# Attention's row maxima: turned first and split out of PSUM, against split in SBUF and turned

**Profiler page.** The page is one execution under the profiler, slowest core; times in us unless marked ns, Lnnn a source line. Parts: engine busy times, 40 slices in busy tenths (PEclk is TensorE's granted clock), DMA queues, the critical chain, the costliest instruction groups (busy, mean ns, idle before and its releaser), DMA issues. The chain is left out here.

```text
span 3834.3 us, 50413 instructions
## 1 busy us (share of the span) xinstructions
PE 3452.5 (90%) x18396; PEld 1994.4 (52%) x18396; DVE 2188.9 (57%) x4525; ACT 1686.6 (44%) x3092; POOL 2162.6 (56%) x1523
## 2 busy tenths in 40 slices
PE   6989995999999999999999999999996888877996
PEld 5777874544444444444444444444442666653442
DVE  3222222866666766666666666676670466663544
ACT  2101110356556555655555655655654122224553
POOL 2333433366666666666666666666665546542676
PEclk9999998799999999999999999999998889898998
DMA  4343334201101110110110210110101455438662
GB/s 149 100 131 103 106 107 128 89 15 57 45 21 49 45 43 26 45 46 24 48 48 24 53 43 18 57 45 21 49 18 41 141 205 171 171 118 210 156 157 82
DMA packets 183799, 307.19 MB, mean 80 GB/s; under 512 B 47104, under 2 KB 55680, under 8 KB 181888
## 3 DMA queue, kind: packets, MB, share of 16 engines
q1 hardware_dynamic: 171904, 266.20, 24.0%
q0 software_dynamic: 11648, 37.76, 3.0%
HBM read 188.57 MB, written 114.29 MB: 79 GB/s over the span
## 5 line engine op out<-in xcount | busy, mean ns | idle before, releaser
L516 ACT ACTIVATE probs<-ps_s 128x512 f32<-128x512 f32 (+3 forms) x2560 | 1226.0, 534 | 852.0 <-PE ps_s L667 830.0
L575 POOL TENSOR_TENSOR pairs<-probs 128x1024 f32<-128x1024 f32 (+2 forms) x640 | 1227.8, 1938 | 646.4 <-ACT probs L516 646.4
L602 DVE TENSOR_REDUCE part_max<-ps_m 128x1 f32<-128x512 f32 x1536 | 960.0, 683 | 262.4 <-PE ps_m L657 258.8
L657 PE MATMUL ps_m<-k_st,q_st 96*128 96x512 f32 (+3 forms) x2560 | 962.2, 406 | 91.3 <-DVE part_max L602 54.3
L667 PE MATMUL ps_s<-q_st,k_st 98*128 98x512 f32 (+3 forms) x2560 | 995.6, 404 | 16.7 <-ACT probs L516 12.1
L667 PEld LDWEIGHTS ps_s<-q_st,k_st 98*128 98x128 f32 x2560 | 484.0, 191 | 547.2 <-issue 282.7
L598 DVE CUSTOM_DVE_ANT_0 scratch<-ps_m,causal 128x128 f32<-128x128 f32 (+3 forms) x1024 | 463.7, 488 | 405.4 <-PE ps_m L657 400.6
L657 PEld LDWEIGHTS ps_m<-k_st,q_st 96*128 96x128 f32 x2560 | 496.1, 194 | 362.9 <-DVE part_max L602 205.6
L678 PE MATMUL ps_o<-probs,v_st 128*32 128x512 f32 (+3 forms) x5120 | 614.8, 553 | 0.5 <-POOL probs L559 0.5
L262 PE MATMUL ps_qk<-x_hi,w_hi 128*128 128x512 f32 x640 | 258.8, 404 | 84.7 <-DVE prod L235 60.6
L689 PE MATMUL ps_l<-pairs,ones 128*32 128x512 f32 (+1 forms) x2560 | 312.2, 560 | 0.9 <-POOL pairs L575 0.9
(11 more groups left out here) (92 smaller groups left out, 3521.4 us busy)
## 6 DMA issues: line engine op xcount, KB each, us to landing
qk_halves<-halves SPq DMA_DIRECT2D x160, 256.0 KB
q_st<-qk_halves SPq DMA_DIRECT2D x64, 512.0 KB, 4.9
x_in<-x_chunks SPq DMA_DIRECT2D x9, 2048.0 KB, 9.9
q_st<-qk_halves SPq DMA_DIRECT2D x64, 256.0 KB, 3.6
att_o<-o_sb SPq DMA_DIRECT2D x64, 256.0 KB, 2.5
x_hi<-x_high SPq DMA_DIRECT2D x32, 512.0 KB, 4.9
x_lo<-z SPq DMA_DIRECT2D x32, 512.0 KB, 4.0
t_st<-x_hi SPq DMA_DIRECT2D x32, 512.0 KB, 11.7
```

The costliest lines, as they stand in the source:

```text
L516: act.activation(probs[:, x % RING, j, off:CH], ps_s[:, n % SB, off:CH], ACT.Exp, scale=HD ** -0.5).then_inc(exp_done, 1)
L575: pool.tensor_tensor(pairs[:, x // 2 % 2, heads, off:CH], probs[:, (x - 1) % RING, heads, off:CH], probs[:, x % RING, heads, off:CH], ALU. ...
L602: dve.tensor_reduce(part_max[:, j, t, g:g + 1], ps_m[:, bank, 0:w], AX.X, ALU.max).then_inc(m_used, 1)
L657: pe.matmul(ps_m[:, bank, 0:w], q_st[0:ROWS, c, j, t % TPC * P:(t % TPC + 1) * P], k_st[0:ROWS, p % 2, g * CH:g * CH + w], start=True, sto ...
```

**Old kernel.**

- Median of 3 runs: 3809.82 us (3804.61 to 3814.55)
- Profiled execution's own time, and its span: 3836.06 us, 3834.3 us
- Busy: PE, DVE, ACT, POOL: 90%, 57%, 44%, 56%
- L602 DVE reduction of a unit, 128 x 512: x1536, 683 ns
- L575 POOL sums of pairs (`pairs`<-`probs`): x640, 1938 ns
- L516 ACT exponential: x2560, 534 ns
- L657 PE units of the first pass: x2560, 962.2 us busy, 91.3 us idle before, 54.3 of it until L602
- Mean granted TensorE clock: 0.947

**Computes.**

```python
qkv = x @ w_qkv.T + b_qkv
q, k = apply_rope(q, 0), apply_rope(k, 0)
scores = einsum('bhqd,bhkd->bhqk', q, repeat(k, GROUP)) / sqrt(HEAD_DIM)
attn = softmax(where(causal, scores, -1e20))
x = layernorm(x + einsum('bhqk,bhkd->bhqd', attn, v) @ w_o.T + b_o)
x = layernorm(x + ffn(x[:, perm]))   # per head: up, exact gelu, down
```

**Change tried.**

`finish` keeps only the reduction to `neg_max`. The transpose takes `neg_max` itself (16 columns in place of 32). The "rows" unit rounds the turned rows out of PSUM into the first part, then subtracts that part from the same PSUM rows into the second. The two parts lie beside each other on 16 partitions, and the two DMA loads read them there. Semaphores are renamed to fit.

```diff
-        max_halves = sb("max_halves", [P, 2, GRP, TPC], F32R)
-        max_rows = sb("max_rows", [2 * GRP * TPC, P], F32R)
+        max_rows = sb("max_rows", [GRP * TPC, 2, P], F32R)
...
                 for half in range(2):
-                    first = half * GRP * TPC
...
-                                 max_rows[first:first + GRP * TPC, :].bitcast(F32)).then_inc(rows_loaded, DMA)
+                                 max_rows[:, half, :].bitcast(F32)).then_inc(rows_loaded, DMA)
...
-                dve.tensor_reduce(neg_max[:, :, :], part_max[:, :, c * TPC:(c + 1) * TPC, :], AX.X, ALU.max, negate=True).then_inc(max_step, 1)
-                dve.wait_ge(max_step, done + 1)
-                dve.tensor_copy(max_halves[:, 0, :, :], neg_max[:, :, :]).then_inc(max_step, 1)
-                dve.wait_ge(max_step, done + 2)
-                dve.tensor_tensor(max_halves[:, 1, :, :], neg_max[:, :, :], max_halves[:, 0, :, :].bitcast(F32),
-                                  ALU.subtract).then_inc(max_step, 1)
+                dve.tensor_reduce(neg_max[:, :, :], part_max[:, :, c * TPC:(c + 1) * TPC, :], AX.X, ALU.max, negate=True).then_inc(max_found, 1)
...
-                dve.tensor_copy(max_rows[:, :], ps_m[0:2 * GRP * TPC, (p * NUNIT + n) % MB, 0:P]).then_inc(m_used, 1)
+                turned = ps_m[0:GRP * TPC, (p * NUNIT + n) % MB, 0:P]
+                dve.tensor_copy(max_rows[:, 0, :], turned).then_inc(max_cut, 1)
+                dve.wait_ge(max_cut, before + 1)
+                dve.tensor_tensor(max_rows[:, 1, :], turned, max_rows[:, 0, :].bitcast(F32), ALU.subtract).then_inc(m_used, 1)
...
-                    pe.wait_ge(max_step, (p * CPB + UNITS[n][1]) * 3 + 3)
-                    pe.transpose(ps_m[0:2 * GRP * TPC, bank, 0:P], max_halves[:, :, :, :].rearrange("p a j t -> p (a j t)").bitcast(F32),
+                    pe.wait_ge(max_found, p * CPB + UNITS[n][1] + 1)
+                    pe.transpose(ps_m[0:GRP * TPC, bank, 0:P], neg_max[:, :, :].rearrange("p j t -> p (j t)"),
                                  ident[:, :]).then_inc(m_ready, 1)
```

More of the change, by code:

```diff
@@ L403, in attend @@
         m_used = sem("m_used")
-        max_step = sem("max_step")
+        max_found = sem("max_found")
+        max_cut = sem("max_cut")
         rows_loaded = sem("rows_loaded")
@@ L606, in finish @@
             def finish(p, c, n):
-                done = (p * CPB + c) * 3
                 dve.wait_ge(m_used, p * NUNIT + n + 1 + MB)
-                dve.tensor_reduce(neg_max[:, :, :], part_max[:, :, c * TPC:(c + 1) * TPC, :], AX.X, ALU.max, negate=True).then_inc(max_step, 1)
-                dve.wait_ge(max_step, done + 1)
-                dve.tensor_copy(max_halves[:, 0, :, :], neg_max[:, :, :]).then_inc(max_step, 1)
-                dve.wait_ge(max_step, done + 2)
-                dve.tensor_tensor(max_halves[:, 1, :, :], neg_max[:, :, :], max_halves[:, 0, :, :].bitcast(F32),
-                                  ALU.subtract).then_inc(max_step, 1)
+                dve.tensor_reduce(neg_max[:, :, :], part_max[:, :, c * TPC:(c + 1) * TPC, :], AX.X, ALU.max, negate=True).then_inc(max_found, 1)
             def rows(p, n):
```

**Estimate beforehand.** The prediction took TensorE to bound the attention stage. Idle time of 52.8 us plus 15 x 3.4 us of clock loss made 104 us, less a few us for remaining waits: a gain of 100 us, 3710 us, range 3685 to 3765 us.

**Effect.** The edit saved 1.7% of the run time.

| | before | after |
|---|---|---|
| Median | 3810.03 us (3804.61 to 3814.55) | 3745.01 us (3743.96 to 3748.20) |
| Ratio, 95% interval | | 0.9826 (0.9810 to 0.9843) |
| Profiled execution, its span | 3836.06, 3834.3 us | 3743.97, 3742.2 us |
| Mean granted TensorE clock | 0.947 | 0.957 |

The change is worth 65 us between timed executions and 92 us between the two profiled ones.

What follows compares the result with a forecast made beforehand.

Steps and rivals of the forecast that it cites:

- TensorE bounds the stage: Attention stage: TensorE was taken as busy for all of an ordinary 20 us, at a granted clock of 1.00.
- the freed time would all be on the path: Attention stage: 104 us of idle time and clock loss would go, as TensorE has nothing else to wait for there.
- GpSimd's use of SBUF holds the split: VectorE's split of the maxima: two 128 x 16 instructions held, averaging 578 and 797 ns, one at 2.37 us.
- a subtraction with one input in PSUM isn't held: New subtraction beside the copy out of PSUM (274 ns, not held): about 0.3 us, hidden by the three banks.
- The feared other side: New subtraction held 2.3 us in each of 64 chunks: 256 us lost, about 3960 us; given little, 0.03 for slower.
- The step that failed: Attention stage: forecast gain of 100 us, from 104 us less a few us for waits that remain.
- 52.8 us of idle time: TensorE's waits for the first reduction behind held splits, about one for each of the 15 later pairs, would go.
- the clock term: TensorE's clock drop to 0.83 in the 20 us with each wait: 3.4 us, for each of 15 pairs.
- upper end: New subtraction held only where the split was: about half of the gain left, 3765 us.

**Why the prediction was right in kind and too large in size.**

The main cause: before the change, two tiny VectorE instructions with all inputs in SBUF (copy and subtraction on 128 x 16, 0.17 us when free) were held by GpSimd's pair sums. In each of 15 pairs of a batch and a key head this took 2.2 us, where the subtraction alone was held (the short form), or 4.6 us, where both were (the long form). TensorE, whose three banks weren't freed meanwhile, idled 1.8 or 4.0 us and then ran at a lower granted clock. The split out of PSUM isn't held. With the subtraction alone put back into the kernel after, and a reduction in the copy's place, it took 3799.9 us; with a reduction also in the subtraction's place 3748.8 us. With both old instructions back the time was 3809.9 us.

- The prediction said that TensorE bounds the stage and that the freed time would all be on the path. Right: between the profiled executions TensorE's waits on VectorE's reductions fell by 51 us (52.8 to 1.6), the clock's loss by some 42 us, and the time by 92 us.
- It said that GpSimd's use of SBUF holds the split. Right: with GpSimd's sums cut to half length the longest holds fell from 2374 and 2262 ns to 1296 and 1186 ns. It compared the held 2.37 us with a sum of 1938 ns on average; the sums of the shape in question take 2378 ns, which fits better.
- It said that a subtraction with one input in PSUM isn't held. Right: 277 to 279 ns in all 64, under the expected 0.3 us, and 30 of them ran inside a GpSimd sum. The feared other side (holds of 2.3 us in each chunk, some 3960 us) did not come. When the turned rows were split with SBUF operands at the same place, holds did come, once for each pair with its long form, and all of the gain was lost: 3846 us.
- The step that failed is the size: 100 us forecast, 65 us measured. The sum was 52.8 us of idle time plus 15 times 3.4 us of lost clock, 104 us, less a few. Two things in it are off, one small and one large.
- The small one is the clock term. It took the one long form that it had looked at for all 15. In that trace 11 were long, with 3.4 us of clock each, and 4 short, with 1.8 us: 45 us in place of 51. And the granted clock was already falling (0.84 from 1524 to 1529 us) while TensorE idled, so close to 1 us for each long form stands in both terms. By the pitch from pair to pair the long form costs 6.6 us and the short one 3.7 us, 11 x 6.6 + 4 x 3.7 = 87 us, against 92 us measured between the profiled executions; the 5 us between these two is not attributed.
- The large one, 26 us, is the choice of the execution. The waits were read from a profiled execution of 3836 us, and their sum was taken off a timed median of 3810 us. Whether a hold takes the short or the long form is decided where VectorE's copy and GpSimd's sum start within 20 ns of each other, and it differs from one execution to the next. By the pitches 15 x 3.7 + 3 x 2.9 = 64 us, so about 3 of 15 holds would have been long in the timed executions. That is an estimate; they left no trace, and this cause of the 26 us is argued, not shown. What supports it: traces with 11, 11 and 5 long holds had spans of 3834, 3830 and 3813 us; the kernel with the subtraction alone put back, all 15 holds short, took 3799.9 us, and the one that turned first but split in SBUF, with all 15 long, 3846.0 us, and 37 of the 42 timed executions of the kernel before lie between these two.
- The four timed executions of the first comparison were quick ones. In 38 later executions the kernel before had medians of 3831, 3840 and 3842 us, and the control with two harmless reductions was 82 us faster than the first of these. So 65 us is the gain over four quick executions, and against most of the others it is some 80 to 95 us, unless the chips differ.
- The range of 3685 to 3765 us held the time, but partly by luck: its upper end stood for half of the gain lost to a new hold, which never came, and it happened to leave room for the real cause.

**What to carry to other kernels.**

Look at minimum, median and maximum of a small instruction, not at its mean: 175 ns beside 2.3 us is a hold, and the instruction of the other engine that ends with it is the holder. While GpSimd streams through SBUF, put the small VectorE work of a tight chain where one input comes from PSUM, or use a reduction; moving it elsewhere in the order, with its operands left in SBUF, may only move the hold. Before a wait from a trace is taken off a median, compare the trace's own execution with that median and count the events by kind.

**What the runs showed of the hardware.**

- Start times within 20 ns of each other, of a VectorE copy and a GpSimd sum, decide over 2.9 us in each of 15 places. The 42 timed executions of the kernel before scattered from 3804.6 to 3849.0 us; the four of the kernel after, with the race gone, from 3744.0 to 3748.2 us. That the race makes up all of this scatter was not shown.
- Only VectorE pays for it: GpSimd's 128 x 1024 sums took 2378 ns on average in the kernel before and in the kernel after alike.
- A TensorE wait of only 1.77 us was followed by granted clocks of 0.81 and 0.63 in the next two 3 us windows, and the short form cost 3.7 us from pair to pair, twice its idle time.
- Four GpSimd instructions of 1060 ns in place of two of 1938 ns cost GpSimd 90 us more busy time over the kernel (1317.8 against 1227.8 us), and yet the kernel took 49 us less.
